# Shared half batches between the steps behind attention, and expert results scattered to their tokens, in a decoder layer on one core

## The chip, the cores and the metric

One core of a Trainium2 chip runs the whole layer in one launch. The metric is device time in microseconds; the times below are of three runs and of one profiled execution. TensorE is the matrix engine, ScalarE, VectorE and GpSimd work beside it, and SyncE (SP) issues most of the transfers. Each engine takes its instructions in order and waits on semaphores.

## The reference

Eight sequences of 512 tokens with 256 features (B, S, D). In float32:

```python
x = x + attention(layernorm(x))              # 16 heads of 16
x = x + softmax(n @ ctx.T / 16) @ ctx        # n = layernorm(x), ctx: 64 rows per batch
h = layernorm(x)
w, idx = top_k(softmax(h @ w_router.T), 2); w = w / w.sum()      # 8 experts
moe = sum over the 2 chosen e of w_e * (relu(h @ w1[e].T) ** 2) @ w2[e].T     # F = 256
shared = (relu(h @ ws1.T) ** 2) @ ws2.T      # FS = 512
out = x + shared + moe
```

## The kernel before

Work goes by batch (512 tokens) through attention: `batch(b, par)` on each engine is a list of 16 slots in which scores, exponentials and values of batch b run, with the steps of other batches written between them by hand: the projections of b + 2, the output projection, norm and context attention of b - 1 (`project_out`, `row_norm(a, 0)`, `context_logits`, `context_values`), and the second norm, router and ranks of b - 2 (`row_norm(a, 1)`, `router`, `route`, `count_rows`, `send_rows`). GpSimd then scatters the normed rows of a batch to an HBM array x_rows, ordered by expert, with 8 indirect transfers of 128 rows (`scatter_rows`, L1918). The normed rows, transposed, go to x_turned in HBM (`turned_store`). After batch 7 these steps have no attention left to stand beside: they run as a chain for batches 6 and 7 (TensorE's list from `values(B - 1, 1, SLOTS - 1)` on).

Then VectorE computes the table of tiles (which expert, which row; `table_done`). 72 tiles of 128 rows follow: load, transpose, three-pass product with w1 (L825: high x high, high x low, low x high parts in fp32r), relu and square, transpose, three-pass product with w2, copy to yt on ScalarE (L1165), and a plain store of the tile to y_rows. The weights w1, w2 are split in high and low parts ahead of it (L1126, L1131, L1666). Tiles are pipelined over two PSUM banks per step.

Last come the shared blocks: each batch in two halves of 256 tokens (n = 2b + h). A half is loaded from x_turned, split into two parts (`shared_hi` on ScalarE, `shared_lo` on VectorE), multiplied with ws1 (24 matmuls of 256 columns, `shared_up`), relu, square and split again (`shared_relu`, `shared_square`, `shared_hidden_hi`, `shared_hidden_lo`), and multiplied with ws2 (24 more, `shared_down`). VectorE adds the result to the residual (`shared_add`), and the two expert rows of each token, which GpSimd gathers from y_rows with 64 indirect transfers (L1973), with their weights (`experts_add`). A batch is then stored.

## Time and profile before

| | us |
|---|---|
| median of 3 runs | 971.09 (969.57 to 971.31) |
| the profiled execution | 969.9, span 968.1 |
| attention, up to the last values | about 648 |
| chain, table, last rows | 648 to 716 |
| 72 tiles | 716 to 862 |
| 16 shared halves and the last store | 862 to 968 |

TensorE is busy 89% of the span, VectorE 71%, ScalarE 62%, GpSimd 26%. Busy time of TensorE is modelled where matmuls overlap. Clock is the share of the full level (2.4 GHz) that was granted; 0.5 is the lower level.

### The profile page before, as it was taken

What the parts mean: (1) busy time and instruction counts of PE and PEld (TensorE: products, weight loads), DVE (VectorE), ACT (ScalarE), POOL (GpSimd) and SP (SyncE); (2) the same over time, 40 slices, a digit from 0 to 9 for tenths busy, and PEclk for the clock granted to TensorE, in tenths of its full rate; (3) what the DMA queues carried; (4) which work ended last, traced back from release to release, by engine and by line L of the source; (5) the groups of instructions that cost most, each with busy time, mean ns of one, the idle gap of its engine ahead of it and who ended that gap; (6) DMA issues with size and microseconds to landing.
All of it is one profiled execution on the core that took longest, in us unless ns stands there. A gap on an engine that the chain in (4) does not pass through costs nothing. (4 is left out here: it accounts for less than half of the span.)

```text
span 968.1 us, 17903 instructions
## 1 busy us (share of the span) xinstructions
PE 857.0 (89%) x5232; PEld 512.7 (53%) x5232; DVE 682.6 (71%) x1664; ACT 597.5 (62%) x1355; POOL 249.6 (26%) x245
## 2 busy tenths in 40 slices
PE   4599999999989999999999999986239999989996
PEld 2223335335435444444543533445239999989996
DVE  3678687788777878878878788724646656646776
ACT  3237676676666667576567567665226666668773
POOL 1104211311250260242143030030430000025775
PEclk9679999999999999999999999996559999999999
DMA  3725931224143234134225425010244444434654
GB/s 109 172 49 125 197 102 52 66 67 94 45 131 75 52 118 85 37 102 113 52 78 142 94 73 205 4 45 27 88 130 127 138 132 141 134 120 133 180 181 142
DMA packets 91717, 100.64 MB, mean 104 GB/s; under 512 B 14822, under 2 KB 85606, under 8 KB 91366
## 3 DMA queue, kind: packets, MB, share of 16 engines
q1 hardware_dynamic: 85478, 82.70, 30.9%
q0 software_dynamic: 6144, 16.79, 5.6%
q8 instruction: 46, 0.75, 0.4%
q14 instruction: 49, 0.40, 0.2%
HBM read 59.26 MB, written 39.85 MB: 102 GB/s over the span
## 5 line engine op out<-in xcount | busy, mean ns | idle before, releaser
L1324 DVE TENSOR_REDUCE mneg<-bank 128x1 f32<-128x512 f32 x512 | 335.8, 683 | 110.4 <-PE bank L570 108.5
L1053 ACT ACTIVATE probs<-bank 128x512 f32<-128x512 f32 x512 | 284.3, 602 | 197.2 <-PE bank L625 195.6
L570 PE MATMUL bank<-KS,QS 96*128 96x512 bf16 x512 | 201.9, 396 | 26.1 <-DVE mneg L1324 15.5
L625 PE MATMUL bank<-QS,KS 98*128 98x512 bf16 x512 | 195.1, 384 | 1.9 <-ACT probs L1053 1.5
L638 PE MATMUL bank<-probs,VO 128*32 128x512 f32 x1024 | 136.4, 604 | 6.7 <-ACT o_sb L999 6.1
L625 PEld LDWEIGHTS bank<-QS,KS 98*128 98x128 bf16 x512 | 50.4, 99 | 137.1 <-ACT probs L1053 74.5
L1973 POOL DMA_INDIRECT got<-y_rows,result_now x64 | 71.0, 1109 | 178.7 <-DMA y_rows<-yt 153.1
L570 PEld LDWEIGHTS bank<-KS,QS 96*128 96x128 bf16 x512 | 50.1, 98 | 116.4 <-DVE mneg L1324 79.8
L1918 POOL DMA_INDIRECT x_rows<-xn,rows_i x64 | 66.6, 1041 | 35.7 <-DVE rows_i L1536 19.1
L825 PE MATMUL bank<-w,xT 128*128 x432 | 71.8, 302 | 0.2 <-DVE xT L1723 0.2
L825 PE MATMUL bank<-w,hT 128*128 x432 | 69.3, 295 | 0.1
L1908 POOL TENSOR_TENSOR rstd<-var,minus_half 128x4 f32<-128x4 f32 x16 | 16.4, 1024 | 203.5 <-DVE var L1387 203.5
L545 PE MATMUL bank<-xnT,wqk 128*128 128x512 f32 x128 | 63.7, 626 | 1.9 <-ACT qk L984 1.3
L825 PEld LDWEIGHTS bank<-w,xT 128*128 128x128 f32 x432 | 57.7, 194 | 3.1 <-issue 1.1
L1723 DVE TENSOR_TENSOR xT<-bank,xT 128x256 fp32r<-128x256 f32 x72 | 30.6, 425 | 40.3 <-ACT xT L1143 40.3
L825 PEld LDWEIGHTS bank<-w,hT 128*128 128x128 f32 x432 | 56.0, 189 | 0.5 <-issue 0.5
L825 PE MATMUL bank<-xs,ws 128*128 128x256 f32 x384 | 48.0, 281 | 5.2 <-DVE xs L1801 5.2
L1895 POOL TENSOR_TENSOR rest<-qk,parts 128x512 f32<-128x512 f32 x28 | 32.5, 1159 | 76.1 <-DVE parts L1289 76.0
L825 PEld LDWEIGHTS bank<-xs,ws 128*128 128x128 f32 x384 | 46.3, 188 | 5.8 <-DVE xs L1801 3.8
L825 PE MATMUL bank<-ws,hs 128*128 128x256 f32 x384 | 48.5, 283 | 1.0 <-DVE hs L1812 1.0
L836 PE MATMUL bank<-ident,xt 128*128 128x128 f32 x144 | 29.2, 285 | 21.9 <-DMA xt<-x_rows 20.7
L825 PEld LDWEIGHTS bank<-ws,hs 128*128 128x128 f32 x384 | 47.0, 190 | 1.2 <-DVE hs L1812 1.2
(139 smaller groups left out, 1253.2 us busy)
## 6 DMA issues: line engine op xcount, KB each, us to landing
qk_parts<-parts SPq DMA_DIRECT2D x32, 384.0 KB, 2.5
QS<-qk_parts SPq DMA_DIRECT2D x192, 64.0 KB, 3.1
KS<-qk_parts SPq DMA_DIRECT2D x192, 64.0 KB, 3.2
xt<-x_rows SPq DMA_DIRECT2D x72, 128.0 KB, 2.0
y_rows<-yt SPq DMA_DIRECT2D x72, 128.0 KB, 1.9
xs<-in_x SPq DMA_DIRECT2D x8, 512.0 KB, 6.3
x_turned<-xrT SPq DMA_DIRECT2D x8, 512.0 KB, 3.1
xs<-x_turned SPq DMA_DIRECT2D x16, 256.0 KB, 5.1
```

Of the source, the lines that this page charges most:

```text
L545: mm = pe.matmul(projected(a, i)[:], wqk[:, k, c * P:(c + 1) * P], xnT[0][:, k, :], start=(k == 0), stop=(k == KD - 1))
L570: pe.matmul(bank[4 + n % 2][:], QS[par][0:KS_ROWS, m, q * P:(q + 1) * P], KS[par][0:KS_ROWS, m, :], start=True, stop=True).then_inc(mx_rea ...
L625: pe.matmul(bank[n % NSB][:], KS[par][0:KM_ROWS, h, kb * P:(kb + 1) * P], QS[par][0:KM_ROWS, h, :], start=True, stop=True).then_inc(s_read ...
L638: mm = pe.matmul(bank[6][32 * j:32 * j + 32, :], VO[par][:, kb, g * GH + j, :], probs[:, kb % 2, j, :], start=(kb == 0), stop=(kb == TB - 1))
L825: mm = pe.matmul(dst, a[i], b[j], start=(n == 0), stop=(n == 3 * len(pairs) - 1))
L836: mm = pe.transpose(bank[u % 2][:, k * P:(k + 1) * P], xt[:, u % RING, k * P:(k + 1) * P], ident[:])
L1053: act.activation(probs[:, s % 2, j, :], bank[(GH * s + j) % NSB][:], ACT.Exp, scale=HD ** -0.5).then_inc(exp_done, 1)
L1324: dve.tensor_reduce(mneg[:, g % 2, m % GH * TB + q:m % GH * TB + q + 1], bank[4 + n % 2][:], AX.X, ALU.max, negate=True).then_inc(max_done, 1)
L1723: dve.tensor_tensor(xT2[1][:, u % 2].rearrange("p k s -> p (k s)"), bank[u % 2][:, 0:D], xT2[0][:, u % 2].rearrange("p k s -> p (k s)").bi ...
L1895: pool.tensor_tensor(rest[:, i % 2, :], qk[:, i % 2, :], parts[:, 0, CHUNKS[i], :], ALU.subtract).then_inc(r1_done, 1)
L1918: pool.indirect_dma_start(x_rows, bass.IndirectOffsetOnAxis(ap=rows_i[:, i, t:t + 1], axis=0), normed(a, 1)[:, t, :], None).then_inc(rows_ ...
L1973: pool.indirect_dma_start(got[:, t, i, :], None, y_rows, bass.IndirectOffsetOnAxis(ap=result_now[:, par, i, t:t + 1], axis=0)).then_inc(go ...
```

## The change

- Six of the 16 shared halves (n = 0 to 5, three batches) are computed between the steps of the chain behind attention, on every engine's list. Their weights and halves 0 and 1 are split during batch 7. Four of their squares are made on GpSimd. Halves 6 to 9 are loaded, and 6 and 7 split, in the tile loop; ten halves stay behind the tiles.
- Relu, square and split of the shared blocks go over 512 elements at a time and no longer over 256. Two PSUM banks per product of a half are used in turn.
- The place and the weight of each token and choice go with its row: GpSimd scatters 8-byte pairs to meta_rows beside x_rows (`scatter_meta`, 64 more indirect transfers). SP loads a tile's pairs (`meta_load`), ScalarE applies the weight in the copy to yt, and GpSimd scatters each finished tile to its tokens' rows of y_rows (72 indirect transfers). This replaces the plain stores.
- The gathers are gone: SP loads the results of a batch with two plain transfers of 512 KB (`results_load`), GpSimd adds the two, VectorE adds the sum. The results lie where w1 and w2 lay. The output is stored by halves.
- w1 and w2 are loaded straight into the place of their low parts, after the last scores and values of attention and no longer in batch 7; their splits are spread over the chain, four of VectorE's eight behind the table.
- The rows of unused tiles are read from a spare area, zeroed beforehand; the table is three steps shorter.

```diff
+META = 2 * RING
+EARLY = 3
+HALVES = 2 * B
...
+            def half_load(n):
+                b, h = divmod(n, 2)
+                if n >= 2:
+                    sp.wait_ge(xsl_done, n - 1)
+                sp.wait_ge(turned_out, 16 * (b + 1))
+                apart(sp)
+                sp.dma_start(xs3[:, h], x_turned[b, :, :, h * HB:(h + 1) * HB]
...
+            half_load(0)
+            half_load(1)
+            context_load(B - 1)
+            sp.wait_ge(s_ready, 64 * B)
+            sp.dma_start(w1[1][:].bitcast(F32), w1_t).then_inc(w1_in, 16)
+            sp.wait_ge(pv_done, SLOTS * B)
+            sp.dma_start(w2[1][:].bitcast(F32), w2_t).then_inc(w2_in, 16)
+            half_load(2)
+            half_load(3)
+            sp.wait_ge(zeros_set, 1)
+            sp.dma_start(x_rows[SPARE:].rearrange("(e p) d -> p e d", p=P),
+                         zeros[:].unsqueeze(1).to_broadcast([P, E, D])).then_inc(zero_out, 16)
+            sp.dma_start(meta_rows[SPARE:].rearrange("(e p) c -> p e c", p=P),
+                         pads[:, E:2 * E, :]).then_inc(zero_out, 16)
+            turned_store(B - 2)
+            half_load(4)
+            half_load(5)
+            turned_store(B - 1)
+            sp.wait_ge(pj_done, 2 * B)
...
+                sp.dma_start(meta_rows[bass.ds(row, P), :], pads[:, e, :]).then_inc(zero_out, 16)
...
+            def meta_load(t, row):
+                if t >= META:
+                    sp.wait_ge(yt_out[t % RING], 16 * ((t - META) // RING + 1))
+                sp.dma_start(mt[:, t % META, :], meta_rows[bass.ds(row, P), :]
+                             ).then_inc(mt_in[t % META], 16)
...
+            for n in range(RING):
+                tile_load(n, rows[n])
+            sp.wait_ge(meta_out, 16 * 2 * TB * B)
+            for n in range(RING):
+                meta_load(n, rows[n])
+            for n in range(RING, TILES):
+                row = tile_row(n)
+                tile_load(n, row)
+                meta_load(n, row)
+                if n in (META, META + 1):
+                    half_load(2 * EARLY + n - META)
+                if n in (2 * META, 2 * META + 1):
+                    half_load(2 * EARLY + 2 + n - 2 * META)
...
+            for u in range(RING):
+                sp.wait_ge(yt_out[u], 16 * (TILES // RING))
+            sp.wait_ge(l2_done, TILES)
+            for b in range(3):
+                results_load(b)
+            half_load(10)
+            for b in range(3, 5):
+                results_load(b)
+            half_load(11)
+            for b in range(5, B):
+                results_load(b)
+            half_load(12)
+            half_out(0)
+            half_out(1)
+            half_load(13)
+            half_out(2)
+            half_out(3)
+            half_load(14)
+            half_out(4)
+            half_out(5)
+            half_load(15)
+            for n in range(6, HALVES):
+                half_out(n)
+            sp.wait_ge(out_done, 16 * HALVES)
...
+            pe.wait_ge(ws_lo, 2)
+            values(B - 1, 1, SLOTS - 1)
+            shared_up(0, 0)
+            in_end = turn_sums(B - 1, NG - 1, in_end)
+            shared_up(0, 1)
+            in_end = turn_heads(B - 1, 0, in_end)
+            in_mid = turn_heads(B - 1, 1, in_mid)
+            shared_up(1, 0)
+            in_end = project_out(B - 1, 0, in_end)
+            in_mid = project_out(B - 1, 1, in_mid)
+            shared_up(1, 1)
+            for k in range(KD):
+                in_mid = front_transposes(B - 2, 1, k, in_mid)
+            in_mid = router(B - 2, in_mid)
+            shared_down(0, [0])
+            in_end = front_transposes(B - 1, 0, 0, in_end)
+            in_mid = front_transposes(B - 1, 0, 1, in_mid)
+            shared_down(0, [1])
+            in_mid = context_logits(B - 1, in_mid)
+            in_end = count_rows(B - 2, in_end)
+            shared_up(2, 0)
+            shared_up(2, 1)
+            in_mid = turn_probs(B - 1, in_mid)
+            shared_down(1, [0])
+            in_mid = context_values(B - 1, 0, in_mid)
+            in_end = context_values(B - 1, 1, in_end)
+            shared_down(1, [1])
+            shared_up(3, 0)
+            shared_up(3, 1)
+            shared_down(2)
+            in_mid = front_transposes(B - 1, 1, 0, in_mid)
+            in_end = front_transposes(B - 1, 1, 1, in_end)
+            shared_up(4, 0)
+            in_mid = router(B - 1, in_mid)
+            shared_down(3)
+            in_end = count_rows(B - 1, in_end)
+            shared_up(4, 1)
+            shared_up(5, 0)
+            shared_up(5, 1)
+            shared_down(4)
+            shared_down(5)
+            misc_free(in_mid)
+            misc_free(in_end)
+            pe.wait_ge(relus_done, 4 * EARLY)
+            pe.wait_ge(shared_done, 2 * EARLY)
...
+            for n in range(2 * EARLY, 2 * EARLY + 2):
+                for q in range(2):
+                    shared_up(n, q)
             pe.wait_ge(yt_done, TILES)
...
+            for n in range(2 * EARLY, HALVES):
+                shared_down(n)
+                if n + 2 < HALVES:
+                    for q in range(2):
+                        shared_up(n + 2, q)
...
+                    if b == B - 1 and s in (8, 9):
+                        shared_weights_hi(s - 8)
+                    if b == B - 1 and s in (14, 15):
+                        shared_hi(s - 14)
...
             copy_o(B - 1, NG - 1)
+            for q in range(2):
+                shared_relu(0, q)
             for k in range(KD):
                 copy_oT(B - 1, k)
+            shared_relu(1, 0)
             row_norm(B - 2, 1)
+            shared_hidden_hi(0)
             for k in range(KD):
                 copy_front(B - 2, 1, k)
+            shared_relu(1, 1)
+            shared_hi(2)
             row_norm(B - 1, 0)
             router_exp(B - 2)
             for k in range(KD):
                 copy_front(B - 1, 0, k)
+            shared_hidden_hi(1)
             context_probs(B - 1)
+            shared_relu(2, 0)
             copy_probs(B - 1)
...
+            shared_relu(2, 1)
+            shared_hi(3)
+            weights_hi(0, 0)
+            weights_hi(0, 1)
+            shared_hidden_hi(2)
+            shared_relu(3, 0)
             row_norm(B - 1, 1)
+            shared_relu(3, 1)
+            shared_hi(4)
             for k in range(KD):
                 copy_front(B - 1, 1, k)
+            shared_hidden_hi(3)
+            shared_relu(4, 0)
             router_exp(B - 1)
+            weights_hi(0, 2)
+            shared_hi(5)
+            weights_hi(0, 3)
+            shared_relu(4, 1)
+            shared_square(4)
+            shared_hidden_hi(4)
+            for q in range(2):
+                shared_relu(5, q)
+            shared_square(5)
+            shared_hidden_hi(5)
+            for i in range(4):
+                weights_hi(1, i)
...
+                if s in (META + RING, META + RING + 1):
+                    shared_hi(2 * EARLY + s - META - RING)
+            for n in range(2 * EARLY, HALVES):
+                for q in range(2):
+                    shared_relu(n, q)
+                if n + 2 < HALVES:
+                    shared_hi(n + 2)
+                shared_square(n)
+                shared_hidden_hi(n)
...
             finish(row_stats(B - 1, 0))
+            shared_hidden_lo(0)
             row_offset(B - 1, 0)
             router_logits(B - 2)
+            shared_lo(2)
             finish(route(B - 2))
             context_max(B - 1)
+            count_on(B - 2)
+            finish(send_rows(B - 2))
+            shared_hidden_lo(1)
             context_invert(B - 1)
-            count_on(B - 2)
+            shared_add(0)
             for i in range(2):
                 context_add(B - 1, i)
             finish(row_stats(B - 1, 1))
+            shared_lo(3)
             row_offset(B - 1, 1)
-            finish(send_rows(B - 2))
...
+            shared_hidden_lo(2)
+            shared_add(1)
+            weights_lo(0, 0)
+            weights_lo(0, 1)
+            shared_lo(4)
+            shared_hidden_lo(3)
             router_logits(B - 1)
-            for i in range(2, 4):
-                split_lo(w1[1], w1raw, w1[0], i, w1_hi, w1_lo)
+            shared_add(2)
             finish(route(B - 1))
+            shared_lo(5)
             count_on(B - 1)
             finish(send_rows(B - 1))
...
+            weights_lo(0, 2)
+            weights_lo(0, 3)
+            shared_hidden_lo(4)
+            shared_add(3)
+            shared_hidden_lo(5)
+            shared_add(4)
+            for i in range(4):
+                weights_lo(1, i)
+            shared_add(5)
...
+            for n in range(2 * EARLY, HALVES):
+                shared_hidden_lo(n)
+                if n + 2 < HALVES:
+                    shared_lo(n + 2)
+                if n > 2 * EARLY:
+                    shared_add(n - 1)
+                i = n - 2 * EARLY
+                for k in {2: (0, 1), 3: (2, 3), 4: (4, 5), 5: (6, 7), 6: (8, 9), 7: (10, 11),
+                          8: (12,), 9: (13,)}.get(i, ()):
+                    experts_add(k)
+            shared_add(HALVES - 1)
+            for n in range(14, HALVES):
+                experts_add(n)
...
+                    if 3 <= b < B - 1 and s in (1, 2, 3, 4):
+                        scatter_meta(b - 3, [s - 1])
...
+            shared_square(0)
             row_inverse_std(B - 2, 1)
             row_inverse_std(B - 1, 0)
+            shared_square(1)
+            scatter_rows(B - 2)
             row_inverse_std(B - 1, 1)
-            scatter_rows(B - 2)
+            shared_square(2)
+            shared_square(3)
+            scatter_meta(B - 2)
             scatter_rows(B - 1)
-            def fetch_results(b, par):
-                pool.wait_ge(now_done, b + 1)
-                apart(pool)
-                for t in range(TB):
-                    if not (isinstance(b, int) and b == 0):
-                        pool.wait_ge(add2_done, TB * (b - 1) + t + 1)
-                        apart(pool)
-                    for i in range(2):
-                        pool.indirect_dma_start(
-                            got[:, t, i, :], None, y_rows,
-                            bass.IndirectOffsetOnAxis(ap=result_now[:, par, i, t:t + 1],
-                                                       axis=0)
-                        ).then_inc(got_in[t], 16)
...
+            scatter_meta(B - 1)
+            for t in range(TILES):
+                pool.wait_ge(yt_done, t + 1)
+                pool.indirect_dma_start(
+                    y_rows, bass.IndirectOffsetOnAxis(ap=mt[:, t % META, 0:1].bitcast(I32), axis=0),
+                    yt[:, t % RING, :], None).then_inc(yt_out[t % RING], 16)
+            for n in range(HALVES):
+                b, h = divmod(n, 2)
+                if h == 0:
+                    pool.wait_ge(got_in[b], 32)
+                pool.tensor_tensor(got[:, b, 0, 2 * h:2 * h + 2, :],
+                                   got[:, b, 0, 2 * h:2 * h + 2, :],
+                                   got[:, b, 1, 2 * h:2 * h + 2, :], ALU.add
```

## Rows read from the trace of the kernel before

**Rows 1.** The page: busy tenths of TensorE in 40 equal slices of the span.
```profile
PE   4599999999989999999999999986239999989996
```

**Rows 2.** Table of stages: busy us (x instructions) per engine, clock, DMA share, GB/s.
```profile
600.00:650.00 50.00, 46.07 (x292) 21.06 (x288) 27.27 (x82) 34.67 (x73) 8.78 (x9) 1.00 0.10 36
650.00:675.00 25.00, 17.39 (x96) 14.56 (x97) 10.61 (x49) 12.22 (x27) 2.05 (x2) 0.73 0.08 27
675.00:700.00 25.00, 7.41 (x42) 6.01 (x40) 16.00 (x60) 8.50 (x13) 10.51 (x11) 0.50 0.19 68
700.00:710.00 10.00, 0.00 (x0) 0.00 (x0) 8.28 (x12) 0.00 (x0) 8.47 (x6) 0.50 0.48 164
710.00:720.00 10.00, 2.90 (x13) 2.55 (x14) 0.85 (x2) 1.02 (x3) 1.62 (x2) 0.50 0.51 157
...
900.00:950.00 50.00, 50.00 (x424) 50.00 (x423) 38.44 (x93) 38.72 (x116) 39.33 (x36) 1.00 0.62 188
```

**Rows 3.** Timeline from the last tiles on: start, us, engine, line, what, count.
```profile
859.86 2.01 PE L825 MATMUL bank<-w,hT 128*128 x12
...
862.18 0.62 ACT L1203 ACTIVATE xs<-xs 128x512 fp32r<-128x512 f32 x1
...
896.02 2.90 PEld L825 LDWEIGHTS bank<-xs,ws 128*128 128x128 f32 x24
...
901.72 2.89 PEld L825 LDWEIGHTS bank<-xs,ws 128*128 128x128 f32 x24
...
957.07 3.14 PE L825 MATMUL bank<-ws,hs 128*128 128x256 f32 x24 [0.96 <-DVE hs L1812]
...
960.25 0.69 DVE L1819 TENSOR_TENSOR xs<-bank,xs 128x512 f32<-128x512 f32 x1 [0.68 <-PE bank L825]
...
963.84 0.88 DVE L1835 SCALAR_TENSOR_TENSOR xs<-got,weight,xs 128x256 f32<-128x256 f32 x2
```

**Rows 4.** Timeline of the hole, with one piece at full clock ahead of it.
```profile
637.13 1.90 PE L659 MATMUL bank<-ctxT,xnT 128*128 128x64 f32 x16
...
664.92 3.65 PE L659 MATMUL bank<-ctxT,xnT 128*128 128x64 f32 x16 [0.78 <-ACT xnT L1019]
...
676.43 0.88 DVE L1420 SCALAR_TENSOR_TENSOR xs<-bank,xr,xs 128x256 f32<-128x256 f32 x2 [0.82 <-PE bank L678]
...
679.61 1.01 POOL L1908 TENSOR_TENSOR rstd<-var,minus_half 128x4 f32<-128x4 f32 x1 [19.87 <-DVE var L1387]
...
683.06 1.97 PE L647 MATMUL bank<-ident,xn 128*128 128x128 f32 x8 [6.74 <-ACT xn L968]
...
697.28 0.17 DVE L1536 CAST rows_i<-place 128x8 int32<-128x8 f32 x1
...
698.23 0.96 POOL L1918 DMA_INDIRECT x_rows<-xn,rows_i  x1 [5.25 <-DVE rows_i L1536]
...
698.94 8.15 SPq L455 DMA_DIRECT2D x_rows<-zeros  x8
...
703.95 4.61 DVE L1666 TENSOR_TENSOR w<-w2raw,w 128x1024 fp32r<-128x1024 f32 x4
704.57 4.83 POOL L1918 DMA_INDIRECT x_rows<-xn,rows_i  x1 [0.31 <-issue]
...
724.39 0.39 ACT L1165 ACTIVATE yt<-bank 128x256 f32<-128x256 f32 x1 [0.27 <-PE bank L825]
```

**Rows 5.** A stage of loads; median us to landing by kind; a GpSimd group (mean ns).
```profile
4.00:6.00 2.00, 0.00 (x0) 0.00 (x0) 1.20 (x4) 0.00 (x0) 0.00 (x0) 1.00 1.04 375
...
xt<-x_rows SPq DMA_DIRECT2D x72, 128.0 KB, 2.0
...
w2raw<-in_w_t SPq DMA_DIRECT2D x1, 2048.0 KB, 12.5
x_rows<-xn,rows_i POOLq DMA_INDIRECT x64, 2.7
...
L1895 POOL TENSOR_TENSOR rest<-qk,parts 128x512 f32<-128x512 f32 x28 | 32.5, 1159 | 76.1 <-DVE parts L1289 76.0
```

More of the change, by code:

```diff
@@ new lines, in shared_down @@
+            def shared_down(n, tiles=range(2)):
+                if tiles[0] == 0:
+                    pe.wait_ge(hsl_done, 2 * n + 2)
+                    if n >= 2:
+                        pe.wait_ge(shared_done, n - 1)
+                for r in tiles:
+                    mm = three_passes(down_bank(n)[:, r * D:(r + 1) * D], [
+                        ([hs[i][:, n % 2, c, r * P:(r + 1) * P] for i in range(2)],
+                         [ws2[i][:, c, :] for i in range(2)]) for c in range(NFS)])
+                if tiles[-1] == 1:
+                    mm.then_inc(down_done, 1)
@@ L1920, in scatter_rows, with scatter_meta, shared_square @@
                             normed(a, 1)[:, t, :], None).then_inc(rows_out, 16)
+            def scatter_meta(a, tiles=range(TB)):
+                for t in tiles:
+                    for i in range(2):
+                        pool.indirect_dma_start(
+                            meta_rows, bass.IndirectOffsetOnAxis(ap=rows_i[:, i, t:t + 1], axis=0),
+                            meta[:, a * TB + t, i, :], None).then_inc(meta_out, 16)
+            def shared_square(n):
+                if n >= 1:
+                    pool.wait_ge(hsl_done, 2 * n)
+                for q in range(2):
+                    pool.wait_ge(relus_done, 2 * n + q + 1)
+                    pool.tensor_tensor(sq_s[:, q, :], relu_s[:, q, :], relu_s[:, q, :], ALU.mult
+                                       ).then_inc(sqs_done, 1)
             def batch(b, par):
@@ L1946, in _ @@
             inverse_std(0)
[L1947 removed]
+            pool.wait_ge(w_in, 16 * 9)
             add_bias(0)
@@ L2013, in turned, with placed @@
         return np.swapaxes(np.asarray(w), -1, -2)
+    def placed(rows):
+        pair = np.zeros(rows.shape + (2,), np.float32)
+        pair[..., 0] = np.ascontiguousarray(rows).view(np.float32)
+        return pair
     ctx = np.asarray(ctx_1024)
```

529 lines of the change are left out of this document (179 added, 350 removed).

## The prediction

> **What bounds the kernel now.** I read the strips of the page first: TensorE is busy nine tenths and more in nearly every slice, except in a hole at 650 to 720 us [rows 1]. The table of stages puts numbers on it: TensorE works 17.4 of 25 us at a mean granted clock of 0.73, then 7.4 of 25, nothing in 700 to 710 and 2.9 of 10, all at 0.50, the lower level (1.2 GHz); VectorE and GpSimd are the busy ones there in turn [rows 2]. Behind it run 72 expert tiles up to 861.9, and then the 16 shared half batches in which TensorE is busy 50.0 of 50 us [rows 2, 3]. So three stages follow one another, and TensorE bounds the second and third only. The hole is a chain (project, norm, context, norm, router, rank, scatter, load), in which each engine waits for another [rows 4].
>
> **What leaves the end.** One shared half is 48 matmuls of 256 columns; its weight loads start 5.70 us apart (896.02 and 901.72), at full clock with no gap [rows 3]. Sixteen halves and their start take 861.87 to the last matmul's end at 960.21; the adds, a late gathered row and the last store take 7.9 more to 968.1 [rows 3]. So the end costs 106.2 now. After the change ten halves stand there:
> - TensorE: 10 x 5.7 = 57.0.
> - The start: halves 6 and 7 are split inside the tile loop, so up(6), up(7) follow the last tile with no wait. down(6) needs, in ScalarE's order after up(6), the second relu, the split of half 8, two squares and two high parts (six passes of 0.62), then a last low part on VectorE (0.69) [rows 3]: 4.4 us, against 2.85 for up(7). Stall 1.5.
> - The last store: three VectorE operations of 0.69 [rows 3] in place of the present adds and the wait for the gather, then the same 3.3 from the issue: 5.3.
> - Loads: results are now 16 loads of 512 KB, 8.4 MB, plus three halves of 0.26 queued among them on SP, 9.2 MB before half 12 lands. Plain loads with 1 KB rows moved 375 GB/s in one stretch, and the two weight arrays, 4.2 MB issued back to back, landed 12.5 us after the second issue, about 330 GB/s [rows 5]. At 340 that is 27 us, from 3.5 us after the last tile (scatter of the last result) plus 1.5 of latency: half 12 is there 32 us after it. ScalarE asks for it ahead of the square of half 10, at about 26. It then waits in order, and down(10), due at 32, starts at about 36. With smaller stalls at halves 10 and 11 I take 4.5 (0 at 375 with an early start, 10 at 300).
> - GpSimd adds 16 pairs at 1.16 us [rows 5] off the path, but VectorE may be held up: 0.5.
> Sum 57.0 + 1.5 + 5.3 + 4.5 + 0.5 = 68.8, which is 37.4 less than 106.2.
>
> **What is put into the hole.** Six halves, 34.2 us of TensorE at full clock against 42 us of idle time in 650 to 720 (25 - 17.4, 25 - 7.4, 10, 10 - 2.9) [rows 2]. By total they fit. But every queue is in order, so I walked the chain with the new order, with TensorE at full clock, 0.6 us for a ScalarE pass over 512 elements, 0.69 on VectorE, 1.16 x 2 on GpSimd for a square, 1.27 for an indirect transfer (0.96 and 0.30 between), and compared moments:
> - up(0), up(1) are four pieces of 1.42 around the projections; the square of half 0 (2.3 on GpSimd) stands ahead of a row inverse. The last projection ends some 1.7 later than now.
> - ScalarE's split of half 2 stands ahead of row_norm(7, 0), and its data are queued behind both weight arrays, now issued at 648.7 and 12.5 us long [rows 5]. The weights land at 661.2, the half a microsecond later, and row_norm(7, 0), 2.1 long, ends at 665.7, 3.6 later than now.
> - down(0), up(2) and half of down(1) stand around context logits and probabilities. At full clock the logits take 1.90 and not 3.65 [rows 4], which pays some of it: the last context add ends at 679 for 677.3 [rows 4].
> - GpSimd now sends the rows of batch 6 (8 x 1.27 = 10.2, from about 673) ahead of the row inverse of batch 7: 684.0 for 680.6 [rows 4]. Behind that it squares half 2, and ScalarE waits for this square (hidden_hi(2)) ahead of row_norm(7, 1); TensorE has down(2), 2.85, ahead of the transposes. These start at about 690.7 for 683.1 [rows 4].
> - Router, ranks: VectorE loses a 2.35 us weight split from the path and gets shared_add(2) and shared_lo(5). rows_i is ready at 702.4 for 697.3 [rows 4], so +5.
> - GpSimd has put the 8 transfers of batch 6's place and weight (10.2) ahead of the last rows; they end just then, hidden. The last 8 rows start at 702.5, the eighth 8.9 later, and it lands in 2.7 [rows 5]: 714.1. Before, they were sent from 698.2 on and had landed by about 713.5, since one of them took 4.83 for 0.96, just while VectorE ran four weight subtractions, 703.95 to 708.56 [rows 4]. The new VectorE list behind the table is 11.4 us long, mostly such subtractions, so I take one such stall: 718.
> - The 8 transfers of batch 7's place and weight come last, and ScalarE waits for their load in the first tile_result. They start at 716.6, the last 8.9 later, land in 2.7 and are loaded in 2.0 [rows 5]: 730.2; without the stall 726.3. Before, the first result was copied at 724.4 [rows 4]. So +6 (bound below +2). The 8 small zero stores that SP adds to its loop (8.15 us for 8 now [rows 4], 11 then), and the 11.4 us of VectorE work end at about 720, under this cover; were the place and weight there early, these would set a start 3 us later than now.
>
> The Trainium skill has a rule on that stall (SBUF — State Buffer, SBUF: two separate sides): GpSimd and a VectorE operation with two SBUF inputs exclude each other on a shared port pair for a whole instruction. By it every one of the ten subtractions behind the table could hold back the 16 transfers beside it, and by my estimate from it the start would come up to 7.5 us later than without, for the 3.9 that I take. The case's row agrees in one place, 4.83 us; the transfer at 698.23 ran its usual 0.96 beside short VectorE operations [rows 4].
>
> **The clock.** The walk is at full clock. The trace speaks against that all along: with TensorE busy 17.4 of 25 us the mean was 0.73, and from 675 to 720 it was 0.50 [rows 2]. The inserted blocks make it denser until 659, then come transposes and a router with small operands as before, and again at 684 to 690 it idles. At half clock each inserted block and each chain piece doubles: the walk with half clock from 664 on gives TensorE work without a pause, values of context ending at 688, router at 712, down(5) at 739 and the first result at about 746, +22. The dense stretches should raise it again in part. I take +11 between 6 and 22, nearer to the lower, since half the idle time is gone.
>
> **Beside attention**: two weight splits (1.05 on ScalarE, 1.2 on VectorE each) and two half splits in the last batch, where ScalarE is busy 34.7 and VectorE 27.3 of 50 us and TensorE 46.1 [rows 2]; ScalarE waits for TensorE there and TensorE for it, so a part shows: +1.5 (0 to 4). Eight more small transfers per batch on GpSimd, 10.2 us of some 78, idle time: 0. **In the tile loop** TensorE keeps its work. GpSimd scatters a tile in 1.25 of 2.0 us, meta loads are eight ahead, VectorE loses 4.6 us of side work once: 0 (-2 to +4).
>
> **Sum**, against the profiled execution's 969.9 (span 968.1 and 1.8 around it): -37.4 + 11 + 1.5 = -24.9, 945.0. The median of the runs is 971.1, 1.2 higher: **946**.
>
> **Rivals.**
> - *The hole swallows them (0.2).* Clock full, no stalled transfer, loads in time: -37.4 - 4.5 + 2 + 1.5 = -38.4, 933. For it: 34 into 41 us. Against: the ScalarE and GpSimd queues above.
> - *Half clock all through, TensorE the bound of the hole (0.22).* -37.4 + 22 + 1.5 to 3: 958. For it: clock 0.50 from 675 to 720 [rows 2].
> - *The results come too slowly (0.05).* At the 188 GB/s of 900 to 950 [rows 2] 9.2 MB take 49 us, half 12 comes 22 us later, 968: nothing gained. Against: that stretch had DMA busy 0.62 only, with gathers.
> - *Slower: GpSimd paces the tile loop (0.04).* Each result's scatter must be written by GpSimd between VectorE's squares. It decides from over 2.0 us a tile; at 2.6 us, 72 x 0.6 = 43 us come on top: 989. For it: one transfer of 4.83. Against: the usual 0.96 [rows 4].
>
> **How the numbers follow.** The forecast, partly restored clock, has 0.49, and its own range is 938 to 954. The 8 in 10 range takes in most of the first two rivals: 931 to 962. Under 0.2% (2 us) a measurement cannot tell from no change. The first three cases are faster (0.91); the load rival straddles (0.02 faster, 0.02 same, 0.01 slower), with the last one: faster 0.93, same 0.02, slower 0.05.
>
> **What would show it.** Last matmul of the tiles some 10 us later than 861.9, shared halves 5.7 apart behind it, ten of them, with a pause at about the fifth; GpSimd's row inverse of batch 7 behind eight transfers; ScalarE's row_norm(7, 1) behind the copy of a GpSimd square; the first tile result waiting for its place and weight; mean clock in 660 to 720 between 0.6 and 0.9. Wrong: a tile period over 2.1 us, a clock of 0.5 or 1.0 all through, or no pause for half 12.

## The result, and the profile after the change

The changed kernel takes **961.1 us** (median of 4 runs, 959.7 to 962.6), the kernel before 971.2 beside it: ratio 0.990 (95% interval 0.988 to 0.992), 10.1 us less where 25 were forecast. The time is inside the range of 931 to 962, at its upper edge. The profiled execution has a span of 957.9 against 968.1.

I cut each span at three places: the first context addition of batch 6 (line 1499 after, 1420 before), the first copied tile result, and the end of the last tile's matmuls. The **hole** is the stretch between the first two.

| us | to the addition | to the first result | tiles | end | span |
|---|---|---|---|---|---|
| before | 645.6 | 78.8 | 137.5 | 106.2 | 968.1 |
| after | 647.0 | 99.2 | 137.4 | 74.3 | 957.9 |
| difference | +1.4 | +20.5 | -0.1 | -31.9 | -10.2 |
| predicted | +1.5 | +6 to +22, taken +11 | 0 | -37.4 | -24.9 |

So the end gives nearly what was expected, and the hole behind attention takes back twice what was allowed for it. The page shows the hole no longer as empty but as long:

```profile
PE   4599999999989999999998999998764899999887
...
PEclk9679999999999999999999999998986999999999
```

The table of stages of the changed kernel (columns as in [rows 2]) answers to [rows 2]:

```profile
650.00:675.00 25.00, 20.74 (x148) 19.70 (x147) 13.28 (x48) 11.82 (x24) 7.95 (x8) 0.86 0.90 273
675.00:700.00 25.00, 19.11 (x129) 17.90 (x127) 15.60 (x32) 11.83 (x27) 17.14 (x16) 0.86 0.16 53
700.00:725.00 25.00, 14.48 (x112) 14.08 (x112) 17.32 (x50) 12.00 (x21) 15.01 (x13) 0.80 0.37 75
725.00:750.00 25.00, 14.30 (x97) 13.75 (x96) 11.71 (x21) 7.10 (x19) 13.15 (x12) 0.73 0.36 76
```

TensorE's mean clock in the hole is 0.86, 0.86, 0.80 and 0.73, not 0.50: with the shared blocks in it, it is up for most of the time, and half clock is not the main reason for the length of the hole. At one place it is on the path: the 24 matmuls of down(2) at 692.00 take 5.49 where they take 3.04 at full clock, and the transposes of row_norm(7, 1) stand behind them. Nor is any engine full: TensorE works 21 and 19 of 25 us up to 700 and 14 of 25 behind it, GpSimd 17 at most. Most of the added time must lie in waits. The timeline of the changed kernel's hole, the answer to [rows 4]:

```profile
648.60 0.96 POOL L1952 DMA_INDIRECT x_rows<-xn,rows_i  x1 [0.30 <-issue]
...
658.44 2.07 ACT L1036 ACTIVATE xn<-xs,offset,rstd 128x256 f32<-128x256 f32 x4 [4.59 <-DMA x_rows<-xn,rows_i]
...
686.51 0.96 POOL L1952 DMA_INDIRECT x_rows<-xn,rows_i  x1 [0.30 <-issue]
...
689.65 0.63 ACT L1196 ACTIVATE hs<-sq_s 128x512 fp32r<-128x512 f32 x1 [8.29 <-POOL sq_s L1969]
...
692.00 5.49 PE L849 MATMUL bank<-ws,hs 128*128 128x256 f32 x24 [3.64 <-DVE hs L1714]
...
705.92 0.96 POOL L1960 DMA_INDIRECT meta_rows<-meta,rows_i  x1 [0.30 <-issue]
...
710.63 0.17 DVE L1611 CAST rows_i<-place 128x8 int32<-128x8 f32 x1 [2.66 <-DMA meta_rows<-meta,rows_i]
711.58 0.96 POOL L1952 DMA_INDIRECT x_rows<-xn,rows_i  x1 [4.70 <-DVE rows_i L1611]
714.78 1.43 POOL L1952 DMA_INDIRECT x_rows<-xn,rows_i  x1 [2.24 <-issue]
716.52 4.19 POOL L1952 DMA_INDIRECT x_rows<-xn,rows_i  x1 [0.30 <-issue]
...
725.61 0.33 SPq L486 DMA_DIRECT2D meta_rows<-pads  x1
...
731.92 1.94 SPq L496 DMA_DIRECT2D xt<-x_rows  x4
...
737.50 0.66 PE L930 MATMUL bank<-ident,xt 128*128 128x128 f32 x2 [9.46 <-DMA xt<-x_rows]
```

Five delays are to be seen. (1) Batch 5's rows now alternate with its weights on GpSimd; the last leaves at 648.60, behind the 4 MB of expert weights issued at 647.3, and lands as row_norm(6, 1) starts at 658.44, after 4.59 of waiting. (2) The square of half 2 stands behind batch 6's eight row transfers, and with it ScalarE for 8.29. (3) The copy of batch 7's places waits until batch 6's weights have landed, since they share rows_i. (4) Batch 7's eight row transfers take 16.3 us (711.58 to 727.87) for 13.7. (5) SyncE's 16 small and large stores last until 725.9. The first tile load leaves 4.1 behind the last of batch 7's row transfers (727.87), where it was 1.7 before, and takes 5.6 from issue to use (731.92 to 737.50), where it was 2.3 (713.62 to 715.90). SyncE's last wait ahead of that load is for the landing of batch 7's rows, not for the stores.

At the end TensorE stands before three downs, and two of them run in part at half clock (4.62 and 4.64 for 3.04). A further 0.77 stands before the last down:

```profile
904.55 4.62 PE L849 MATMUL bank<-ws,hs 128*128 128x256 f32 x24 [2.09 <-DVE hs L1714]
...
913.01 3.14 PE L849 MATMUL bank<-ws,hs 128*128 128x256 f32 x24 [0.97 <-DVE hs L1714]
...
921.64 4.64 PE L849 MATMUL bank<-ws,hs 128*128 128x256 f32 x24 [2.61 <-DVE hs L1714]
```

### The profile page after: what moved, and what is told of

It reads as the page before. It is cut to its first block and busy times, and to the rows that moved or that the text cites. A ratio compares the mean times of both kernels' runs of the same rounds, so it can differ in the third digit from the quotient of the medians.

```text
span 957.9 us, 17716 instructions
## 1 busy us (share of the span) xinstructions
PE 856.8 (89%) x5232; PEld 516.9 (54%) x5232; DVE 672.5 (70%) x1551; ACT 588.0 (61%) x1251; POOL 346.1 (36%) x341
## 5 line engine op out<-in xcount | busy, mean ns | idle before, releaser
L2026 POOL DMA_INDIRECT y_rows<-yt,mt x72 | 69.0, 959 | 77.6 <-ACT yt L1300 77.3
L849 PE MATMUL bank<-ws,hs 128*128 128x256 f32 x384 | 58.5, 317 | 21.2 <-DVE hs L1714 19.8
L1960 POOL DMA_INDIRECT meta_rows<-meta,rows_i x64 | 63.3, 990 | 19.0 <-issue 19.0
L849 PEld LDWEIGHTS bank<-ws,hs 128*128 128x128 f32 x384 | 55.4, 223 | 23.1 <-DVE hs L1714 21.2
L1934 POOL TENSOR_TENSOR parts<-rest,parts 128x512 bf16<-128x512 f32 x28 | 32.4, 1159 | 53.4 <-ACT parts L1059 53.4
```

What stands on the lines that cost most here:

```text
L849: mm = pe.matmul(dst, a[i], b[j], start=(n == 0), stop=(n == 3 * len(pairs) - 1))
L1934: pool.tensor_tensor(parts[:, 2, CHUNKS[i], :], rest[:, i % 2, :], parts[:, 1, CHUNKS[i], :], ALU.subtract).then_inc(q3_done, 1)
L1960: pool.indirect_dma_start(meta_rows, bass.IndirectOffsetOnAxis(ap=rows_i[:, i, t:t + 1], axis=0), meta[:, a * TB + t, i, :], None).then_in ...
L2026: pool.indirect_dma_start(y_rows, bass.IndirectOffsetOnAxis(ap=mt[:, t % META, 0:1].bitcast(I32), axis=0), yt[:, t % RING, :], None).then_ ...
```

## The experiments

The **theory**: the hole is paced by the order in GpSimd's and SyncE's queues and by waits on small transfers. Its **rival**: six halves are simply too much work for this stretch, at half clock. Eleven kernels follow. The stretches are of one profiled execution each, the ratio is of the timed runs where there are several:

| us | to the addition | to the first result | tiles | end | span | ratio to before (95%) |
|---|---|---|---|---|---|---|
| results_only | 644.0 | 95.9 | 137.1 | 106.7 | 983.8 | 1.018 (1.014, 1.022) |
| rows_own | 646.3 | 100.1 | 139.2 | 72.8 | 958.4 | 0.987 (0.983, 0.992) |
| small_splits | 646.0 | 105.1 | 133.6 | 74.3 | 958.9 | 0.989 (0.985, 0.993) |
| rows_first | 648.0 | 100.6 | 140.7 | 74.2 | 963.5 | no interval |
| pads_behind | 648.1 | 104.1 | 139.8 | 74.3 | 966.3 | 0.997 (0.995, 0.999) |
| chain_first | 653.0 | 85.9 | 138.6 | 74.2 | 951.7 | 0.982 (0.977, 0.986) |
| chain_second | 647.0 | 93.4 | 135.5 | 74.1 | 950.0 | 0.979 (0.974, 0.985) |
| chain_third | 647.0 | 83.6 | 136.1 | 74.2 | 940.9 | 0.970 (0.966, 0.974) |
| end_order | 647.1 | 102.5 | 140.7 | 70.7 | 960.9 | 0.988 (0.986, 0.991) |
| end_dve | 647.8 | 97.3 | 140.3 | 63.0 | 948.4 | 0.977 (0.973, 0.981) |
| both | 648.4 | 86.3 | 136.2 | 63.0 | 933.9 | 0.958 (0.955, 0.961) |

The changed kernel, end_order and end_dve have the same code up to the end of the tiles, and yet 99.2, 102.5 and 97.3 to the first result and 137.4, 140.7 and 140.3 in the tiles. So effects under 5 us in the first and under 3 in the second are not read from one execution.

**results_only.** The shared blocks are taken out of the hole again; scatter, weights' transfers and plain loads stay.

```diff
-EARLY = 3
+EARLY = 0
...
-            shared_up(0, 0)
...
-            shared_square(1)
```

> The second half of the change alone: expert results scattered to their tokens and loaded plainly, but all 16 halves of the shared blocks stand behind the tiles again, and no shared work in the stretch behind attention. Theory (the stretch behind attention is paced by GpSimd's queue and by waits on it): the weights and places are still scattered, so the last rows of batch 5 land late, row_norm of batch 6 starts about 4.6 late, and the index copy of batch 7 waits for the transfers of batch 6's weights; the first turned tile comes 12 to 17 later than the 715.9 of before, and with an end of 74.3 + 6 x 5.7 = 108.5 against 106.2 the kernel takes 983 to 990. Rival 1 (TensorE's shared blocks at half clock are what delays the stretch): without them the first turned tile is within 3 of 715.9 and the kernel takes 973 to 977. Rival 2 (both halves are free alone): 971 to 973.

Measured 988.3, slower than before. The stretch is 95.9 long without any shared work in it, 17.1 more than before and 3.3 less than with six halves. The end is 106.7, as long as before, though all results come by plain loads. So the two halves of the change are opposite: all that is not the shared halves costs 17 in the hole and gives nothing at an end that TensorE fills anyway; the six halves moved into the hole cost some 3 there, no more than the spread, and give 32. The rival "too much work" falls here for this order of the queues, and so does rival 2.

The 3 is a net figure. Without the halves TensorE's clock is 0.63, 0.50 and 0.50 in the three pieces from 650 to 725, and the chain's own matmuls are slower: context logits take 3.65 for 1.90, context values 3.75 for 1.99. How much the halves cost and how much the clock gives back is not split.

The trace also tells where the 17 lie, and not all of them come from the scattered results. By the time from the addition, the copy of batch 7's places is 7.6 later than before the change (59.2 for 51.6), most of it the wait of row_norm(6, 1) for batch 5's rows. The eight row transfers take 18.8 for 13.7, one of them 7.53 beside six splits of the expert weights in a row. Before the change it was four splits and 4.83: these weights are now loaded behind attention, and more of their splits stand behind the table. The first load leaves 2.2 later behind the transfers and takes 2.4 longer to its use.

```profile
658.23 2.07 ACT L1002 ACTIVATE xn<-xs,offset,rstd 128x256 f32<-128x256 f32 x4 [7.94 <-DMA x_rows<-xn,rows_i]
...
709.14 7.53 POOL L1872 DMA_INDIRECT x_rows<-xn,rows_i  x1 [0.30 <-issue]
```

**rows_own, small_splits, rows_first, pads_behind** each take one delay away.

```diff
-                if not (isinstance(a, int) and a == 0):
+                if 0 < a < B - 1:
                     dve.wait_ge(rows_out, 16 * 2 * TB * a)
                     dve.wait_ge(meta_out, 16 * 2 * TB * a)
...
-                dve.tensor_copy(rows_i[:], place[:, :, bass.ds(a * TB, TB)]
+                dve.tensor_copy((rows_j if a == B - 1 else rows_i)[:], place[:, :, bass.ds(a * TB, TB)]
```

> The changed kernel with one buffer more: batch 7 has its own row indices, so the copy of its places waits for no transfer. Theory (the 2.66 that VectorE waits ahead of that copy on the landing of batch 6's weights are on the path): the copy comes right behind the places (707.2 to 708.2 instead of 710.63), the first turned tile 2 to 3.5 earlier, the kernel 957.5 to 959. But GpSimd ends the scatter of batch 6's weights at 706.9, so not more. Rival (GpSimd's queue would have been late anyway, or the next steps take the time back): within 1 of 961.

```diff
-                lo = (w1, w2)[w][1][:, 2 * i:2 * i + 2]
+                k = slice(None) if w == 0 and i < 2 else slice(0, 1)
+                lo = (w1, w2)[w][1][:, 2 * i:2 * i + 2, :, k]
...
```

> The changed kernel with six of VectorE's eight subtractions that split the expert weights (those behind the table) cut from 1024 elements per partition to 8: it leaves out the low halves of these weights. Theory (GpSimd's descriptors and VectorE's operations with two inputs keep each other out): the gaps between batch 7's eight row transfers, 4.19, 1.80 and 1.97 beside those splits, shrink towards 0.3, the eight take 11 to 13 instead of 16.3, the first turned tile comes 3 to 5 earlier, the kernel takes 956 to 958. Rival (the gaps come from the queue or from something else): the gaps stay, the kernel takes 960 to 961.

```diff
-                        if b >= B - 2:
+                        if b == B - 2:
                             scatter_meta(b - 2, [s - 12])
...
             shared_square(1)
+            scatter_meta(B - 3)
```

> The changed kernel with batch 5's eight row transfers ahead of its eight weight transfers on GpSimd, which go where the queue is idle, after the inverse of batch 7's first half. Theory (row_norm of batch 6 waits 4.6 because the interleaved rows land behind the 4 MB of expert weights): the rows have been sent by 642, land before the weights' load, and row_norm of batch 6 starts 6.8 after the first context addition of batch 6, as before the change, not 11.4. What follows it comes 3 to 4.6 earlier up to the next place that is bound by a queue; the kernel 957 to 961. Rival (ScalarE's or TensorE's inserted shared work would have held it anyway): row_norm's start stays above 10 after that addition.

```diff
                 sp.dma_start(x_rows[bass.ds(row, P), :], zeros[:]).then_inc(zero_out, 16)
-                sp.dma_start(meta_rows[bass.ds(row, P), :], pads[:, e, :]).then_inc(zero_out, 16)
...
-            sp.wait_ge(zero_out, 16 * 2 * (E + 1))
+            sp.wait_ge(zero_out, 16 * (E + 2))
...
             for n in range(RING):
                 tile_load(n, rows[n])
+            for e in range(E):
+                row = sp.value_load(zero_i[0:1, e:e + 1], min_val=0, max_val=SPARE - P)
+                sp.dma_start(meta_rows[bass.ds(row, P), :], pads[:, e, :]).then_inc(zero_out, 16)
+            sp.wait_ge(zero_out, 16 * 2 * (E + 1))
```

> The changed kernel with one move on SyncE: the eight stores of the weights' pads stand behind the first four tile loads instead of between the eight stores of zero rows, and the tile loads wait for the zero rows alone. In the changed kernel these 16 stores take 712.2 to 725.9 and the first tile load leaves 6.3 after the last of them; with small_splits it was 6.8, although the last rows had been sent earlier there. Theory (the pads' stores and their landing are what the first load waits for, or tie with the last rows): the loop ends at 719, the first load leaves when batch 7's rows have landed, 2.5 to 3 behind the last transfer (730.5 instead of 731.9), the first turned tile 1 to 4 earlier, the kernel 957 to 960. Rival (only the rows' landing counts): 961 and the same place of the first load.

All four removed or shortened their own wait, and none moved the kernel by what the wait had measured. rows_own (959.1, its runs 957.0 to 962.9 around the changed kernel's 961.1) copies the places at 711.02 without a wait, but they are ready only then, 64.7 behind the addition for 61.0. Of these 3.7, 2.0 are there at row_norm(6, 1), which waits 6.59 for batch 5's rows in this execution and 4.59 in the changed kernel. GpSimd is free from 709.3 on, waits for the copy and starts the rows at 711.97, as late as before (711.58):

```profile
659.72 2.07 ACT L1037 ACTIVATE xn<-xs,offset,rstd 128x256 f32<-128x256 f32 x4 [6.59 <-DMA x_rows<-xn,rows_i]
...
711.97 0.96 POOL L1953 DMA_INDIRECT x_rows<-xn,rows_j  x1 [2.71 <-DVE rows_j L1612]
```

So this run does not show what the copy's wait is worth. small_splits (960.5, forecast 956 to 958) leaves out the low parts of six of the eight pieces of expert weights, so its output is not the layer's; these are the ones behind the table, where six of the eight splits stand and not four. VectorE's subtractions next to the transfers are cut to 4 elements each, and the long transfer takes 2.07 for 4.19, the last ones 0.96 for 1.80 and 1.97:

```profile
714.91 0.95 POOL L1953 DMA_INDIRECT x_rows<-xn,rows_i  x1 [6.13 <-DVE rows_i L1611]
718.11 1.43 POOL L1953 DMA_INDIRECT x_rows<-xn,rows_i  x1 [2.24 <-issue]
719.84 2.07 POOL L1953 DMA_INDIRECT x_rows<-xn,rows_i  x1 [0.30 <-issue]
```

The eight take 13.3 for 16.3. But they start 4.4 later behind the addition, since the copy of the places waits 4.80 for 2.66, and SyncE's last store goes out at 731.1 with the first load 6.8 behind it, at 737.88. rows_first (965.3, one run, forecast 957 to 961) starts row_norm(6, 1) 7.1 behind the addition for 11.4 (8.1 before the change), and loses it again at the copies of the places: batch 6's waits 3.22 for batch 5's weights, batch 7's 5.24 for batch 6's. pads_behind (968.2, forecast 957 to 960) has its first turned tile (the first that TensorE transposes) 88.2 behind the addition for 90.5, as forecast, since the first load leaves at 732.47, 1.7 behind the last row transfer. But the kernel is slower: the small stores now stand beside the transfers of batch 7's weights, the last of these, sent at 743.2, has landed only when their load leaves at 750.42, and the first result waits 8.03 for it. In rows_first, small_splits and pads_behind the next wait takes back what the removed one gave.

**chain_first, chain_second, chain_third** change them together, and more: all squares are on ScalarE, and the splits and shared halves stand elsewhere in VectorE's, ScalarE's and TensorE's lists. So they show what another order is worth as a whole and not each part of it. The order in GpSimd's queue of chain_second shows the idea:

```diff
-            shared_square(0)
+            scatter_meta(B - 3, [0, 1, 2])
             row_inverse_std(B - 2, 1)
+            scatter_meta(B - 3, [3])
             row_inverse_std(B - 1, 0)
-            shared_square(1)
-            scatter_rows(B - 2)
+            scatter_rows(B - 2, [0, 1, 2])
             row_inverse_std(B - 1, 1)
-            shared_square(2)
-            shared_square(3)
+            scatter_rows(B - 2, [3])
             scatter_meta(B - 2)
             scatter_rows(B - 1)
             scatter_meta(B - 1)
```

> All work of the changed kernel, in another order between the last attention step and the first tile: batch 5's rows leave before its weights, weights of batch 6 leave behind the rows of batch 7, batch 7 has its own indices, all squares are on ScalarE, the inverse of the row deviation of batch 7 stands between transfers of batch 6, norm and transposes of batch 7 stand ahead of the shared blocks they followed, halves 2 and 3 and the spare rows are moved ahead of the 4 MB of weights, and the pads of the weights are stored behind the first four tile loads. Theory (queues and order, not TensorE's blocks, set the 21.6): batch 7's places are ready at 697 to 701, the first turned tile comes at 718 to 724 instead of 737.5, the kernel takes 941 to 948. Rival (the six halves' work on TensorE at half clock and on ScalarE and VectorE fills the stretch): the first turned tile stays above 731 and the kernel above 955.

> A second order of the same work. In chain_first three things held the tiles: the spare rows' 1 MB in attention (3 us there, so they are back behind the weights), the fourth and later tile loads that stood on SyncE behind the wait for the last weights' transfers (a stall of 10.8, since the first result had to wait for its weight until 738.8), and the last shared half, which ended on VectorE at 722. Now all of batch 6's weights leave ahead of batch 7's rows, six tile loads ahead of that wait, routing of batch 6 ahead of the shared copies, the splits of the expert weights and the shared halves are spread over VectorE's idle times. Theory: from the first context addition of batch 6 (647.0 in the changed kernel, 653.0 in chain_first) the first turned tile comes 62 to 68 later instead of 90.5 and 70.2, the first result is late by no more than 3, the kernel takes 938 to 945. Rival (the work of six halves itself fills TensorE, ScalarE and VectorE): 70 or more, the kernel 948 to 953.

chain_first (954.1, forecast 941 to 948): places at 700.2, first turned tile at 723.2, 70.3 behind the addition, with all six halves ahead of it; before the change it was 70.3 too. But the first result waited 7.3 for its weight, and attention was 6 us longer: 3 had been lost before the point where the 1 MB store of spare rows now stood, where the code differs in nothing, and 3 more just behind it. Why the first 3 are lost is not known. chain_second (952.4, forecast 938 to 945) mends attention and misses at the weights: its turned tile comes 72.9 behind the addition, its result waits 12.8. The reason is on SyncE:

```profile
718.90 8.00 SPq L518 DMA_DIRECT2D meta_rows<-pads  x8
734.07 0.90 SPq L496 DMA_DIRECT2D xt<-x_rows  x2
737.93 2.92 SPq L503 DMA_DIRECT2D mt<-meta_rows  x6
```

GpSimd had sent the last weights at 724.6. Behind the eight small stores one register load took 6.2 us, the others about 0.27. chain_third writes the pads once, in attention, by one transfer of 272 KB:

```diff
-                sp.dma_start(meta_rows[bass.ds(row, P), :], pads[:, e, :]).then_inc(zero_out, 16)
...
+            sp.dma_start(meta_rows.rearrange("(a b) c -> a (b c)", a=P),
+                         pads_d.rearrange("(a b) c -> a (b c)", a=P)).then_inc(pads_out, 16)
```

> chain_second with the pads of the weights written once for all rows, by one transfer of 272 KB during attention, so that the eight small stores behind the first tile loads are gone; and with the row registers of the first six tiles loaded ahead of the waits. In chain_second the eight small stores took 718.9 to 726.9, one register load behind them took 6.2 instead of 0.27, the fifth and sixth tile loads left at 734.07 and the first result waited 12.8 for its weight, although the last weights had been sent by 724.6. Theory (SyncE's queue behind the small stores is what holds the first results there): the first weights' load leaves at 726 to 729, the first result is copied at 729 to 733 instead of 740.4, the kernel takes 940 to 945. Rival (the landing of the last weights is what is late): the load leaves after 734, the kernel stays at 948 to 952.

Measured 943.1, as forecast. The weights' load leaves at 728.79, the first result comes 83.6 behind the addition for 99.2, and the first tile load is used 2.3 after its issue. Compared with the 78.8 before the change, the hole costs 5 with both halves of the change in it: six halves of shared work and the scattered weights.

**end_order, end_dve**: the end alone.

```diff
+                shared_square(n)
+                shared_hidden_hi(n)
                 if n + 2 < HALVES:
                     shared_hi(n + 2)
-                shared_square(n)
-                shared_hidden_hi(n)
```

> The changed kernel with one order of ScalarE changed in the ten halves behind the tiles: the copy of half n+2, which waits for its load, stands behind the square and hidden copies of half n instead of ahead of them. In the changed kernel ScalarE waits 3.57, 3.12 and 4.62 for these loads, and TensorE stands 2.1, 1.0 and 2.6 and falls to half clock twice. Theory (those waits, in order, hold the half already there): TensorE's stalls before the downs shrink, the end from the last tile's matmul to the end of the span goes from 74.3 to 68 to 71, the kernel to 955 to 958. Rival (the loads are as late for the up products themselves, which need them): the end stays within 1.5 of 74.3.

end_dve has this too; beside it VectorE makes GpSimd's additions, and the loads go in another order:

```diff
+            for n in range(10, 13):
+                half_load(n)
+                results_load(n - 7)
...
+                for i in range(2):
+                    for k in n:
...
-                pool.tensor_tensor(got[:, b, 0, 2 * h:2 * h + 2, :],
```

> The changed kernel with another end alone: VectorE adds both expert results itself, in two operations per half, and GpSimd adds nothing; ScalarE's copy of half n+2 stands behind the hidden copies (as in end_order, where the end was 70.7 instead of 74.3); the loads of results and halves alternate; the last two halves get their results ahead of their shared sum. In the changed kernel and in end_order VectorE's operations with two inputs from the buffer take 1.78 instead of 0.68 while GpSimd adds. Theory (GpSimd and VectorE keep each other out, and this is what slows the first half of the end): no operation of VectorE there is over 0.8, TensorE's waits before the downs fall from 5.1 to under 2, the end from the last tile's matmul to the span's end is 64 to 67, the kernel takes 951 to 954 with the stretch behind attention as in the changed kernel. Rival 1 (the loads set the stalls): the end stays at 69 to 72. Rival 2 (VectorE, with 16 more operations of 0.64, becomes the bound): above 71.

end_order's end is 70.7 for 74.3, as forecast, but the kernel takes 960.2 where 955 to 958 were expected; in its profiled execution the hole and the tiles are 3 longer each. end_dve (949.6) has an end of 63.0, shorter than forecast. In the changed kernel VectorE beside GpSimd's additions:

```profile
904.41 1.78 DVE L1704 TENSOR_TENSOR xs<-xs,xs 128x512 fp32r<-128x512 f32 x1
906.11 0.68 DVE L1726 TENSOR_TENSOR xs<-bank,xs 128x512 f32<-128x512 f32 x1
906.71 2.86 DVE L1734 TENSOR_TENSOR xs<-got,xs 128x512 f32<-128x512 f32 x2
```

and in end_dve, groups by line from 885 to 950 (busy, mean ns of one):

```profile
L1732 DVE TENSOR_TENSOR xs<-got,xs 128x512 f32<-128x512 f32 x32 | 19.9, 682 | 0.0
L1698 DVE TENSOR_TENSOR xs<-xs,xs 128x512 fp32r<-128x512 f32 x8 | 5.5, 684 | 1.8 <-ACT xs L1167 1.8
```

1.78 becomes 0.68 with GpSimd idle, while the operation with one input in a bank had 0.68 all along. In end_order the lengthened operations are on the path: two of VectorE's low parts take 3.44 for 1.29, and TensorE stands behind each, 1.87 and 2.46, the second time with part of the down at half clock:

```profile
921.13 3.44 DVE L1714 TENSOR_TENSOR hs<-sq_s,hs 128x512 fp32r<-128x512 f32 x2
...
924.62 4.28 PE L849 MATMUL bank<-ws,hs 128*128 128x256 f32 x24 [2.46 <-DVE hs L1714]
```

In end_dve no such pair takes over 1.29, and TensorE stands before the first and the last down alone. The end with all additions on VectorE is shorter than with half of them on GpSimd, 63.0 for 70.7. The order of the loads and of the last two halves was changed with it and not tried alone, so what part of the 7.7 it has stays open.

> chain_third and end_dve together. If the two ends of the tile loop are independent the gains add: 931 to 938. If VectorE or the loads bind at the end, 940 or more.

**both** takes **930.6** (929.7 to 935.8, ratio 0.958, 0.955 to 0.961), the best here: 41 us less than before. The profiled execution in the table took 935.8.

## Why the prediction was right and wrong

- **Attention +1.5, tile loop 0**: +1.4 and -0.1. Both fit, and the exactness is luck: with the same code the tiles took up to 140.7 in other executions, and the addition came between 646.0 and 648.1.
- **The end -37.4**: -31.9. Halves 5.76 apart for 5.7, start stall 1.33 for 1.5, last store 4.7 for 5.3. Mis-sized are the two terms of 4.5 for loads and 0.5 for GpSimd's additions. A pause at about the fifth half came (2.61), but so did 2.09 and 0.97, and two downs partly at half clock for 3.2 more: 8.9 in place of 5.0. The mechanism of the loads term was right: ScalarE waits 3.57, 3.12 and 4.62 for halves 10 to 12. end_order bears out that ScalarE's order of the copy is part of it (3.6). end_dve has 11.3 less in all; of the other 7.7, 4.3 are TensorE's two waits in end_order behind VectorE's lengthened operations, and the rest is not split. The 0.5 had no row behind it; VectorE's 1.78 for 0.68 shows why it was too small.
- **The hole +11**: +20.5. This is the step that failed, and with it the forecast of 25 us less, of which 10 came. Up to the places of batch 7 the walk took its lateness from the shared work; results_only has +17 in the hole with none of it there. The walk listed ScalarE's wait for half 2, GpSimd's row inverse behind eight transfers (687.50) and row_norm(7, 1) behind the copy of the square (8.29 of waiting), and they came. It left out the waits that the weights' transfers add: row_norm(6, 1) for batch 5's last rows (4.59), and the copy of batch 7's places for batch 6's weights, which I had called hidden. It had down(2) at full clock where it took 5.49. It let the eight transfers of batch 7's rows take 13.8 with one stall, where they took 16.3. It sized SyncE's loop at 11 where it is 13.7 (712.2 to 725.9), put the first tile under the cover of the weights' transfers, and had no term for the load of the first rows, which took 5.6 to its use for 2.3 before. By moments: row_norm(7, 0) ends at 668.2 (forecast 665.7), last context addition about 682.3 (679), transposes 697.3 (690.7), rows_i 710.6 (702.4), first result 746.2 (730.2).
- **What I expected to set the first result**, its place and weight, did not: the tiles themselves were later. It did set it in all three chain kernels (waits of 7.3, 12.8 and 4.7), once those were not, and in pads_behind.
- **The clock**: 0.73 to 0.86, inside the forecast band of 0.6 to 0.9. The rival of half clock all through, with +22 and 958, comes nearer to the measured time than the forecast, but for a reason that did not hold: the clock was up most of the time, and chain_third has +5 with the same six halves in the hole.
- **GpSimd's stall**: one of about 3.9 was taken; the eight transfers took 16.3 where 8 x 1.27 - 0.3 = 9.9 is the least. Here small_splits removed 3.0, the 2.24 behind the first remained. By the Trainium skill (SBUF — State Buffer, SBUF: two separate sides), whose rule the prediction named, GpSimd and VectorE with two inputs in the buffer exclude each other; the trace agrees, in both directions: GpSimd's transfer of 4.19 for 0.96, VectorE's operation of 1.78 for 0.68, and 0.68 throughout where an input is in a bank.
- The rival that GpSimd paces the tile loop did not come: a tile's scatter takes 0.96 of about 1.9.

## What to carry to other kernels

Work put into a gap must be judged by the gap's queues and not by its idle total: here six halves added about 3 us to the hole, and the rest of the change 17, in small transfers, waits on them and splits that had moved. When several waits of like size lie beside one another, removing one may show nothing; write down for each queue who stands behind whom, and change the order on all of them at once. And before a second engine gets half of an elementwise job, look whether the first one's rows grow while it works.

## What the runs showed of the hardware that was not expected

- Stores of 8 bytes per partition are not small beside other transfers: behind eight of them one register load took 6.2 us for 0.27 (chain_second), and the first tile load was used 3.2 to 5.6 us after its issue in kernels that had these stores ahead of or right behind it, 2.1 to 2.3 in those that had not (both, chain_third, and before the change). chain_first, where that tile waited for VectorE, is left out.
- GpSimd's second transfer of batch 7 comes 2.24 to 2.45 us after the first in most kernels, with VectorE at short operations, also with small_splits, and not before the change or in chain_first. What it waits for stays open.
- One store of 1 MB of zero rows in the midst of attention came with 3 us lost right behind it (chain_first, one execution); with the store behind the expert weights (chain_second) they were not lost.
- An operation of VectorE with both inputs in the buffer also holds up the indirect transfers that GpSimd issues: beside six splits in a row one took 7.53 us for 0.96 (results_only), and 2.07 in place of 4.19 where the splits were cut to 4 elements (small_splits).
